# Masks, rank tables and mixing weights: copied by ScalarE from SBUF at a register's offset, in place of DMA transfers

### Which function is being tuned?

```python
def attention(x, ...):                        # per sequence b of 32
    q = rope(rms(x @ Wq.T), pos)              # 8 heads of 64; pos = kv_len[b] + 0..63
    k, v = rope(rms(x @ Wk.T), pos), x @ Wv.T # 4 groups of 64
    k_blocks[blk, :, off, :] = k              # into a paged cache, blocks of 16 tokens
    v_blocks[blk, :, off, :] = v
    allowed = (kpos <= pos) & (kpos > pos - 256)
    p = softmax(where(allowed, q @ k_all.T * 256 ** -0.5, -inf))
    return (p @ v_all) @ Wo.T

x = x + attention(x, ...)
x = x + einsum('bct,bcd->bdt', x, w1[subject[b]])                              # mixing over tokens
x = x + x @ W_base.T + ((x @ Wt.T) @ A[i2].T @ B_w[i2].T) @ Wp.T * s2[i2]      # adapter 1 of 4
x = x + x @ W.T + (x @ A3[i3].T) @ B3[i3].T * s3[i3]                           # adapter 1 of 8
```

### Which lines change?

The three tables stay in SBUF. `mtab` holds the whole wide mask; `w1tab` holds the mixing weights on both halves of the partitions; `t2tab` and `t3tab` are read where the setup made them. ScalarE loads the offset from SBUF into a register and copies the slice that the offset selects. Two mask buffers replace three, the buffers `tsel` go, and so do three DRAM tables with the stores that filled them. Per tile two mask transfers, four of rank tables and two of mixing weights go (nine in the words of the change), the four transfers of `usel` and that of `xtok` among others stay. The reordering into `t_s` is done by four copies, one for each sequence and adapter, in place of two.

```diff
-            def load_mask(b):
-                after(sp, S["negs_ready"], 4 * (b - 2))
-                o = sp.value_load(offi[0:1, b:b + 1], min_val=0, max_val=SHIFT)
-                sp.dma_start(mask[b % 3][:], masks[:, bass.ds(o, WK)]).then_inc(l_mask[b % 3], 16)
...
-                    for l, tab, a in ((0, ttab2, a2), (1, ttab3, a3)):
-                        sp.dma_start(tsel[i][:, 2 * u + l].rearrange("p v r c -> p (v r c)"),
-                                     tab[bass.ds(a, 1)].rearrange("a p r c -> (a p) (r c)")).then_inc(l_sel[i], 16)
...
-                after(sp, S["l1_mm"], t - 1)
-                for u in range(2):
-                    s = sp.value_load(subj_s[0:1, 2 * t + u:2 * t + u + 1], min_val=0, max_val=7)
-                    h = slice(64 * u, 64 * u + 64)
-                    sp.dma_start(w1i[i][h, h], wtab[bass.ds(s, 1)].rearrange("a c n -> (a c) n")).then_inc(l_w1[i], 16)
...
-            act.dma_start(w1tab[:], w1.rearrange("s c d -> c s d")).then_inc(S["l_w1tab"], 16)
+            for h in range(2):
+                act.dma_start(w1tab[64 * h:64 * h + 64], w1.rearrange("s c d -> c s d")).then_inc(S["l_w1tab"], 16)
+            act.dma_start(mtab[:], masks).then_inc(S["l_masks"], 16)
...
-            def rank_tables(t):
-
-                act.wait_ge(l_sel[t % 2], 192 * (t // 2 + 1))
+            def mask_of(b):
+
+                o = act.value_load(offi[0:1, b:b + 1], min_val=0, max_val=SHIFT)
+                after(act, S["negs_ready"], 4 * (b - 1))
+                A.activation(mask[b % 2][:], mtab[:, bass.ds(o, WK)], ACT.Copy).then_inc(S["mask_ready"], 1)
+
+            def rank_tables(t, u):
+
+                a2 = act.value_load(ad2_s[0:1, 2 * t + u:2 * t + u + 1], min_val=0, max_val=NE2 - 1)
+                a3 = act.value_load(ad3_s[0:1, 2 * t + u:2 * t + u + 1], min_val=0, max_val=NE3 - 1)
                 after(act, S["z_mm"], t)
-                for v in range(2):
-                    A.activation(t_s[:, :, v], tsel[t % 2][:, :, v].rearrange("p k r c -> p c k r"), ACT.Copy).then_inc(S["t_ready"], 1)
+                for l, tab, a in ((0, t2tab, a2), (1, t3tab, a3)):
+                    A.activation(t_s[:, :, :, 2 * u + l], tab[:, bass.ds(a, 1)].rearrange("p a v r c -> p c (a v) r"),
+                                 ACT.Copy).then_inc(S["t_ready"], 1)
+
+            def mixing(t, u):
+
+                s = act.value_load(subj_s[0:1, 2 * t + u:2 * t + u + 1], min_val=0, max_val=7)
+                after(act, S["l1_mm"], t - 1)
+                h = slice(64 * u, 64 * u + 64)
+                A.activation(w1i[t % 2][h, h], w1tab[h, bass.ds(s, 1)].rearrange("p a n -> p (a n)"), ACT.Copy).then_inc(S["w1_ready"], 1)
...
@@ even block of the loop on ScalarE
                     probs_ev(k, 0)
+                    if t >= 1:
+                        rank_tables(t - 1, 0)
                     if k > 0 and t + 1 < TILES:
                         query_square(t + 1)
                     probs_ev(k, 1)
+                    if n + 1 < NB:
+                        mask_of(n + 1)
                     exps(n, 0)
                     probs_ev(k, 2)
                     probs_ev(k, 3)
...
                     exps(n, 3)
                     if t >= 1:
-                        rank_tables(t - 1)
+                        rank_tables(t - 1, 1)
@@ odd block
                     if n < NB:
+                        mask_of(n + 1)
                         exps(n, 0)
                     probs_ev(k, 2)
                     probs_ev(k, 3)
+                    for u in range(2):
+                        mixing(t, u)
                     if t >= 1:
                         ranks_cross(t - 1)
```

More of the change, by code:

```diff
@@ L91, in build @@
         utab3 = nc.dram_tensor("utab3", [NE3, 2, RANK, 512], f32).ap()
-        ttab2 = nc.dram_tensor("ttab2", [NE2, 128, 2 * RANK, C], f32).ap()
-        ttab3 = nc.dram_tensor("ttab3", [NE3, 128, 2 * RANK, C], f32).ap()
-        wtab = nc.dram_tensor("wtab", [8, NT, NT], f32).ap()
         cst = [sb("cst", [128, NCONST[0]]), sb("cst_few", [NB, NCONST[1]])]
@@ L109, in build @@
         t3tab = sb("t3tab", [128, NE3, 2, RANK, C], f32r)
-        w1tab = sb("w1tab", [NT, 8, 64])
+        w1tab = sb("w1tab", [128, 8, 64])
+        mtab = sb("mtab", [128, WK + SHIFT])
         windows = sb("windows", [128, 4 * CH * 512])
@@ L205, in build @@
         kt_s = [[sb(f"kt_{w}{p}", [128, WK], f32r) for p in range(2)] for w in ("hi", "lo")]
-        mask = [sb(f"mask{i}", [128, WK]) for i in range(3)]
+        mask = [sb(f"mask{i}", [128, WK]) for i in range(2)]
         ot_s = [sb(f"ot_{w}", [128, 4, 128], f32r) for w in ("hi", "lo")]
@@ L221, in build @@
         z_hi = sb("z_hi", [128, 128], f32r)
-        tsel = [sb(f"tsel{i}", [128, 4, 2, RANK, C]) for i in range(2)]
         t_s = sb("t_s", [128, C, 2, 4, RANK], f32r)
@@ L235, in build @@
         gb = bank[7]
-        names = """l_const l_few l_kvc l_kv l_ad l_scale l_table l_wbn l_w3 l_low l_wt l_wpt l_low3 l_w1tab
+        names = """l_const l_few l_kvc l_kv l_ad l_scale l_table l_wbn l_w3 l_low l_wt l_wpt l_low3 l_w1tab l_masks
             set_dve zeroed row0_stored slot_ready blk_ready blkd_ready blkrow_mm blkrow_ev covered same_ready later_ready
@@ L244, in build @@
             kt_mm kt_hi kt_lo s_mm negs_ready exp_done rinv_ready norm_done pt_mm pt_ev pv_mm ot_hi ot_lo
-            wo_mm x1_ready l1_mm x2_hi x2_lo t_ready z_mm z_cross z_sum z_all z_hi z_lo out_mm xo_ready""".split()
+            wo_mm x1_ready mask_ready w1_ready l1_mm x2_hi x2_lo t_ready z_mm z_cross z_sum z_all z_hi z_lo out_mm xo_ready""".split()
         S = {n: sem(n) for n in names}
@@ L249, in build @@
         l_xt = [sem(f"l_xt{i}") for i in range(4)]
-        l_mask = [sem(f"l_mask{i}") for i in range(3)]
-        l_w1 = [sem(f"l_w1{i}") for i in range(2)]
         l_sel = [sem(f"l_sel{i}") for i in range(2)]
@@ L366, in load_tile @@
                 for u in range(2):
-                    a2 = sp.value_load(ad2_s[0:1, 2 * t + u:2 * t + u + 1], min_val=0, max_val=NE2 - 1)
                     a3 = sp.value_load(ad3_s[0:1, 2 * t + u:2 * t + u + 1], min_val=0, max_val=NE3 - 1)
                     a23 = sp.value_load(pair_s[0:1, 2 * t + u:2 * t + u + 1], min_val=0, max_val=NE2 * NE3 - 1)
-                    for l, tab, a in ((0, ttab2, a2), (1, ttab3, a3)):
-                        sp.dma_start(tsel[i][:, 2 * u + l].rearrange("p v r c -> p (v r c)"),
-                                     tab[bass.ds(a, 1)].rearrange("a p r c -> (a p) (r c)")).then_inc(l_sel[i], 16)
                     for l, tab, a in ((0, utab2, a23), (1, utab3, a3)):
@@ L392, in _ @@
                 sp.wait_ge(kv_stored[i], 32 * (PAIRS // 2))
[L393 to L400, removed]
             for h, done, part_ in ((0, "b3_hi", b3_hi), (1, "b3_lo", b3_lo)):
@@ L408, in _ @@
                 sp.dma_start(utab2[8 * j:8 * j + 8, 1], u2c[j]).then_inc(S["u2_stored"], 16)
-            sp.wait_ge(S["u_stored"], 16 * 5)
+            sp.wait_ge(S["u_stored"], 16 * 2)
             sp.wait_ge(S["wo_lo"], C)
@@ L413, in _ @@
                 t = k // 2
-                if k + 3 < NB:
-                    load_mask(k + 3)
                 if k % 2 == 0:
@@ L654, in _ @@
             keys_ev(0)
+            act.wait_ge(S["l_masks"], 16)
+            act.wait_ge(S["meta_ready"], 2)
+            for i in range(2):
+                act.wait_ge(kv_stored[i], 32 * (PAIRS // 2))
+                mask_of(i)
             for g in range(G):
@@ L717, in _ @@
             attn_high(TILES - 1)
-            rank_tables(TILES - 1)
+            for u in range(2):
+                rank_tables(TILES - 1, u)
             mixed_high(TILES - 1)
@@ L845, in _ @@
             V.tensor_copy(pair_s[:], adf[:, 2, :]).then_inc(S["meta_ready"], 1)
-            dve.wait_ge(S["l_w1tab"], 16)
-            V.tensor_tensor(w1tab[:], w1tab[:], con("ident", NT)[:, 0:NT].unsqueeze(1).to_broadcast([NT, 8, 64]), ALU.add).then_inc(S["w1_ident"], 1)
+            dve.wait_ge(S["l_w1tab"], 32)
+            for h in (slice(0, 64), slice(64, 128)):
+                last = V.tensor_tensor(w1tab[h], w1tab[h], ident[h, h].unsqueeze(1).to_broadcast([NT, 8, 64]), ALU.add)
+            last.then_inc(S["w1_ident"], 1)
             def query_first(t):
@@ L918, in soft @@
             def soft(b, g):
-                dve.wait_ge(l_mask[b % 3], 16 * (b // 3 + 1))
+                dve.wait_ge(S["mask_ready"], b + 1)
                 dve.wait_ge(S["s_mm"], 4 * b + g + 1)
@@ L924, in soft @@
                     dve.wait_ge(S["u2_stored"], 32 * (NE3 // 2))
-                V.tensor_tensor_reduce(out=prob[b % 3][:, g, :], in0=sbk[g][:, 0:WK], in1=mask[b % 3][:],
+                V.tensor_tensor_reduce(out=prob[b % 3][:, g, :], in0=sbk[g][:, 0:WK], in1=mask[b % 2][:],
                                        scale=-1.0 / 16, scalar=3.0e38, op0=ALU.add, op1=ALU.min,
@@ L1228, in mix @@
                 pe.wait_ge(S["x1_ready"], t + 1)
```

(6 more changed lines are left out.)

### What does the profiler show before the change?

One profiled execution on the slowest core, in us unless ns is written; L12 is line 12 of the kernel. 1 busy time (PEld: TensorE's weight loads), 2 busy tenths in 40 slices (PEclk: granted clock), 3 DMA queues, 4 the chain that ended last, 5 costly groups with the idle time before them and its releaser, 6 DMA issues.

```text
span 457.2 us, 10300 instructions
## 1 busy us (share of the span) xinstructions
PE 426.6 (93%) x2867; PEld 312.7 (68%) x2867; DVE 332.3 (73%) x936; ACT 258.0 (56%) x686; POOL 268.7 (59%) x240
## 2 busy tenths in 40 slices
PE   5989998889789999999999999999999999999995
PEld 2434444545667878778787877777778777787774
DVE  2998896576768777877768686867777876869632
ACT  1331224434638585857666675858585856666752
POOL 3478267762357666676767675676758666765000
PEclk9999999999989999999999999999999999999999
DMA  7659877654454654545454645545454535454111
GB/s 233 218 189 291 304 231 226 172 140 141 114 156 119 195 164 123 148 129 167 114 177 118 179 135 162 154 123 168 120 153 128 169 107 155 115 156 110 39 58 46
DMA packets 57854, 70.31 MB, mean 154 GB/s; under 512 B 19940, under 2 KB 34148, under 8 KB 57798
## 3 DMA queue, kind: packets, MB, share of 16 engines
q1 hardware_dynamic: 41136, 47.23, 33.7%
q0 software_dynamic: 15456, 22.08, 17.3%
q10 hardware_dynamic: 1206, 0.35, 0.4%
HBM read 79.59 MB, written 11.93 MB: 200 GB/s over the span
## 4 chain that ended last, share of the span: by engine, by line
PE 40%; DVE 16%; ACT 9%; issue 7%; DVEq 1%; ACTq 0%
PE bank L1064 10%; PE bank L1238 10%; PE bank L1213 5%; ACT prob L594 5%; PE bank L1193 4%; PE bank L1201 4%; DVE kt_lo L892 3%; DVE prob L935 2%; DVE t L856 2%; ACT sq L576 2%; DVE qt_lo L892 2%; DVE ss L861 2%; DVE wbn_late L944 2%; PE bank L1245 2%; PE bank L1179 2%
## 5 line engine op out<-in xcount | busy, mean ns | idle before, releaser
L480 POOL DMA_INDIRECT windows<-newkv,idx_all x96 | 105.0, 1094 | 58.7 <-DMA windows<-kvrows_dram,idx_all 38.7
L480 POOL DMA_INDIRECT windows<-kvrows_dram,idx_all x96 | 97.1, 1011 | 34.5 <-issue 29.2
L594 ACT ACTIVATE prob<-prob,negmax 128x336 f32<-128x336 f32 x128 | 72.3, 568 | 65.1 <-DVE negmax L925 65.0
L453 POOL TENSOR_TENSOR rstd<-ms,half 128x8 f32<-128x8 f32 x24 | 46.3, 1929 | 45.6 <-DVE ms L863 26.8
L1077 PE MATMUL bank<-wkv_s,xt_s 128*128 128x512 f32 x128 | 59.0, 619 | 7.1 <-DMA wkv_s<-wkv_dram 5.2
L925 DVE CUSTOM_DVE_ANT_0 prob<-bank,mask 128x336 f32<-128x336 f32 x128 | 57.1, 502 | 2.2 <-issue 1.8
L600 ACT ACTIVATE wbn_late<-bank 112x384 f32<-112x384 f32 x128 | 57.0, 489 | 1.2 <-PE bank L1201 1.2
L1201 PE MATMUL bank<-cst,prob 128*112 128x128 f32 x384 | 56.4, 277 | 0.0
L1077 PEld LDWEIGHTS bank<-wkv_s,xt_s 128*128 128x128 f32 x128 | 24.6, 197 | 39.3 <-issue 36.8
L1213 PE MATMUL bank<-wbn_late,windows 112*64 112x128 f32 x768 | 49.4, 277 | 1.2 <-ACT wbn_late L600 1.1
L1213 PEld LDWEIGHTS bank<-wbn_late,windows 112*64 112x64 f32 x768 | 41.2, 137 | 13.0 <-issue 11.3
(11 more groups left out here) (188 smaller groups left out, 874.7 us busy)
## 6 DMA issues: line engine op xcount, KB each, us to landing
xt_s<-xt_dram SPq DMA_DIRECT2D x32, 256.0 KB, 4.2
mask<-masks_dram SPq DMA_DIRECT2D x32, 168.0 KB
newkv<-kvo SPq DMA_DIRECT2D x16, 256.0 KB, 4.2
tsel<-ttab SPq DMA_DIRECT2D x64, 64.0 KB
usel<-utab SPq DMA_DIRECT2D x128, 32.0 KB
stage<-xtok_dram SPq DMA_DIRECT2D x16, 256.0 KB
out_dram<-w_late SPq DMA_DIRECT2D x16, 256.0 KB, 2.4
windows<-kvrows_dram,idx_all POOLq DMA_INDIRECT x96, 4.1
```

Source lines behind the costliest of these rows:

```text
L453: P.tensor_tensor(rstd[i][:], ms[:], half[:], ALU.pow).then_inc(S[w + "_rstd"], 1)
L480: P.indirect_dma_start(kv_s[b % 4][:, c, :], None, newkv if new else kvrows, bass.IndirectOffsetOnAxis(ap=idx_all[:, new * CH + c, b:b + 1 ...
L594: A.activation(pr, pr, ACT.Exp, bias=negmax[:, g:g + 1], scale=-1.0, accum_out=psum_p[b % 2][:, g:g + 1]).then_inc(S["exp_done"], 1)
```

### What were the times without the change?

| | before |
|---|---|
| time, median of 3 runs | 461.82 us (460.9 to 463.8) |
| the profiled execution: its time, its span | 459.14 us, 457.2 us |
| TensorE matmuls, busy | 426.6 us (93%) |
| TensorE weight loads, busy | 312.7 us (68%) |
| VectorE, busy | 332.3 us (73%) |
| GpSimd, busy | 268.7 us (59%) |
| ScalarE, busy | 258.0 us (56%) |
| transfers of `mask`, of `tsel` (rank tables) | 32 of 168 KB, 64 of 64 KB |
| bytes moved by DMA | 70.31 MB, mean 154 GB/s |

### What did the forecast say?

The prediction took TensorE to bound the kernel (busy 87.78 of 90 us). It summed 461.8 + 2 (mixing copies) - 3 (setup and freed queue) to about 460.5 us, range 454 to 469.

### Did it help?

Change in run time: +1.4%.

The kernel with the copies took 470.56 us (median of 10 runs, 467.76 to 473.55), the kernel before 463.58 us beside it (10 runs, 460.9 to 467.32): a ratio of 1.0144, 95% interval 1.0099 to 1.0189, so 6.7 us lost (463.58 x 0.0144; 7.0 us between the medians). The profiled execution took 471.75 us with a span of 469.8 us.

What follows compares the result with a forecast made beforehand.

Steps and rivals of the forecast that it cites:

- no change: Whole kernel: a time within 1% of the kernel before, chance 0.45.
- The transfers that went: Nine transfers a tile free DMA and queue time that nothing waited for: almost nothing gained in the loop.
- Masks and rank tables fit into idle time: On ScalarE, masks and the first half of the rank tables fit idle stretches of 2.12, 2.86 and 1.18 us.
- The mixing copies "about even" against their slack: ScalarE before the attention copy: 0.54 us and two loads against 0.64 us; 2 us lost over 14 tiles.
- The gain of 1 to 3 us in the setup and from the freed queue: First masks needing no transfer in the setup, and the freed queue, may give 1 to 3 us.
- The rival: Loads holding ScalarE 0.5 us delay mixing and rank, up to 1.35 us a tile: 480 or 470 us; chance 0.25.

### Why was the prediction wrong?

The prediction was 460.5 us (its sum, 461.8 + 2 - 3, gives 460.8), "no change" as the likeliest; measured were 470.56 us against 463.58 us, above its range of 454 to 469.

**The main cause** of the loss is the place of two small copies. A tile is two blocks, an even and an odd one. In the odd block ScalarE now copies the mixing weights behind the probability copies and ahead of the second exponential. With their register loads they push that exponential back by 0.75 us. VectorE's program has the scaling of the last probabilities behind these exponentials and then `xq_lo`, the low part of the input from which TensorE makes its next queries. TensorE's program has that query product at the start of the next block, behind the first transposes of probabilities. TensorE waited for the low part in 14 tiles, where it had done so in one, and a tile went from 21.01 to 21.41 us, 5.9 us over the loop. With the two copies moved into an idle stretch of the even block and everything else of the change left in, the kernel took 462.58 us, 1.0033 of the kernel before (0.9989 to 1.0077). With the two copies alone put into the kernel before, it took 468.98 us, 1.0185 (1.0109 to 1.0262), and a tile 21.38 us.

**The transfers that went, eight a tile by the diff, were worth nothing: right.** The prediction said that no engine on the path waited for them. The share of DMA fell from 0.49 to 0.38 and GpSimd's gathers waited 22.4 in place of 31.6 us, and with all of them gone and no copy in the way (the mixing copies in the even block) the time is that of the kernel before, 1.0033 (0.9989 to 1.0077).

**Masks and rank tables fit into idle time: right.** With the masks fetched by transfers again, the period was 21.44 us, and the time 470.31 us: 32 mask copies of 0.48 us had cost nothing. The rank tables were not taken back alone; that they cost nothing follows from the kernel with all copies and mixing in the even block, which is as fast as the one before.

**The mixing copies "about even" against their slack, 0.1 to 0.2 us a tile: wrong, and this is the step that failed.** The prediction set two copies of 0.27 us and two register loads against 0.64 us of idle time before the attention copy. It was wrong in both of its numbers. The slack was read at the wrong instruction: 0.64 us is ScalarE's idle time before the attention copy, which the delay reaches last. The delay meets something tighter on another engine first. In the kernel before the low part is ready at 299.45 + 0.68 = 300.13 us, and TensorE begins with the queries at 300.63 us:

```profile
299.45 0.68 DVE L892 TENSOR_TENSOR xq_lo<-xt_s,xq_hi 128x512 fp32r<-128x512 f32 x1
...
300.63 0.47 PE L1064 MATMUL bank<-wq_hi,xq_hi 128*128 128x512 f32 x1
```

So at most 0.5 us of delay were free. The runs left less: with the copies alone in that place, a delay of 0.54 us cost 0.25 us a tile, and the whole change, with 0.75 us, cost 0.40 us, so that 0.3 to 0.4 us were free; why it was not all of the 0.5 us is not shown. And the insertion was taken for two copies of 0.27 us that just fit, which left 0.05 us for each load, whose price no row gave; it measured 0.54 us for the copies alone and 0.75 us with the loads. With the copies alone in that place the kernel took 467.83 us, 1.0101 of the kernel before (1.0066 to 1.0135), with the loads alone 464.75 us, 1.0036 (1.0009 to 1.0063). The term was taken as 2 us for 14 tiles and measured 5.9 us over the loop.

**The gain of 1 to 3 us in the setup and from the freed queue: not there.** The kernel with the copies in the even block would have shown it, and is not faster (1.0033, 0.9989 to 1.0077); the sum had taken the upper end, 3 us. That the load of the wide mask at the start costs something was not borne out either: without it the time was 470.31 us. The three kernels that keep most of the change and lose little or nothing in the loop stand at 1.0032 to 1.0036; whether some 1.5 us are lost outside the loop stays open.

**The rival** that was named had the right place (mixing and the exponentials behind it) with another cause, loads of 0.5 us each. The two loads added 0.21 us to the delay (0.75 less 0.54), the copies themselves the larger part, and the rank tables, at which it put 0.45 us a tile, cost nothing. It put 1.35 us on each tile; the loss was 0.40 us. That its 470 us, with half of that hidden, lies beside the measured 470.56 us is luck.

By occupancy nothing of this could be seen: ScalarE was busy 68% of the loop before and 75% after (61.59 and 67.47 of 90 us), TensorE 97.5% with products and 79% with weight loads. The Trainium skill, Perfetto Trace Analysis, section Identifying the Most-Contended Engine, says to optimize first the engine of highest occupancy, and to judge TensorE there by its weight loads and its share of peak. The trace agrees in that the kernel became slower only where TensorE had to wait: the same copies on ScalarE cost 5.9 us in the loop in one place and nothing in another, where ScalarE was busy 77% (69.10 of 90 us).

### What carries over to other kernels?

Before work is put on an engine with idle time, find for each insertion the idle stretch that follows it, and everything that is released in between: each of those results has its own slack on the engine that takes it, and here the smallest one counted: the engine's own idle stretch before the attention copy was 0.64 us long, the slack of the low part of the query input 0.3 to 0.4 us. The same copies belong in the stretch in which the engine waits for something that is itself on the path (2.37 us before the even block's first exponential), where they cost nothing.

### What did the runs show of the hardware?

A small copy on ScalarE costs about half as much as one of five times its length: 0.253 us for 64 elements a partition and 0.485 us for 336 (medians of 32 each). From these two lengths alone that is 0.85 ns an element and an estimated 0.2 us of fixed cost; the copies of 128 elements that reorder the rank tables took 0.42 to 0.43 us, above the 0.31 us that this gives. Two of the copies of 64 elements back to back held the engine for 0.54 us. The Trainium skill, Advanced Engine Details and Errata, section The Read-Write Bubble, says that on ScalarE and VectorE the memory latency shows between instructions and advises large tiles. The trace agrees in that there is such a fixed cost; that the memory latency makes it, no run here shows.

A register load from SBUF shows on ScalarE as 0.27 us in the chain of waits, and as 0.17 to 0.40 us of idle time between two copies. Two loads behind the probability copies, with nothing near that needs them, delayed the engine by 0.13 to 0.18 us in ten of twelve tiles and by 0.41 us in two, so most of the two was hidden there in most tiles; why the idle time of one differs that much was not tried.
